# Graph attention with two rounds: the edges' mask in two buffers, first-round scaling on Pool, new orders on three engines

### What is the reference?

```python
def _gat(h, adj, W, a, out_features):
    Wh = jnp.matmul(h, W)
    Wh1 = jnp.matmul(Wh, a[:out_features])
    Wh2 = jnp.matmul(Wh, a[out_features:])
    e = Wh1 + jnp.swapaxes(Wh2, 1, 2)
    e = jax.nn.leaky_relu(e, negative_slope=ALPHA)
    scores = jnp.where(adj > 0, e, NEG)
    att = jax.nn.softmax(scores, axis=1)
    return jnp.matmul(att, Wh)
...
h = _gat(x, adj, W1, a1, Fout)
h = _gat(h, adj, W2, a2, W2.shape[1])
h = _layernorm(residual + h, g_ln1, b_ln1)
residual2 = h
ff = jnp.matmul(jax.nn.relu(jnp.matmul(h, w_ff1) + b_ff1), w_ff2) + b_ff2
return _layernorm(residual2 + ff, g_ln2, b_ln2)
```

### What does the change do?

The edges' mask gets two buffers, by the parity of the graph, and graph t's mask is made in step t behind the reciprocal of the first round of graph t-1, instead of in the middle of graph t's own first-round scores one step later. The loop's body therefore becomes two steps. The scaling of the first round's rows is one operation on Pool instead of four on VectorE. The sum `add_h` moves in among the first round's masks, the reciprocal of the second round moves behind its second mask, the OR over the codes (`see`) to the step's end and the norm's statistics ahead of the first round's reciprocal. TensorE's order becomes: spread row of round two, turns of h, codes and x, feed-forward, weights of x, turn of y, round two, round one, turn of n, spread row of round one (this was ahead of round one before). On ScalarE the copy of x moves behind the second round's exponentials, and the lowered row of round one to the start of the next step. In most helpers two or three waits change places, as in `keep_h`.

```diff
@@ -383,7 +383,7 @@
         xw_n = sb("xw_n", [P, C, D + 2])
         hw = sb("hw", [P, C, D + 2])
         hw_n = sb("hw_n", [P, C, D])
-        no_edge = sb("no_edge", [P, C, N], BF16)
+        no_edge = [sb(f"no_edge{k}", [P, C, N], BF16) for k in range(2)]
         att = [sb(f"att{k}", [P, C, N]) for k in range(2)]
         low = [sb(f"low{k}", [P, N]) for k in range(2)]
         least = [sb(f"least{k}", [P, C]) for k in range(2)]
...
@@ -453,10 +453,12 @@
             for t in range(4):
                 if t == 2:
                     eng.wait_ge(prep.late_loaded, 16 * len(prep.late_loads))
-                step(t, True, t >= 1, t >= 2, t >= 3, True)
-            with eng.Fori(4, B - 1) as t:
-                step(t, True, True, True, True, True)
-            step(B - 1, True, True, True, True, False)
+                step(t, t % 2, True, t >= 1, t >= 2, t >= 3, True)
+            with eng.Fori(2, B // 2 - 1) as half:
+                for k in range(2):
+                    step(2 * half + k, k, True, True, True, True, True)
+            step(B - 2, 0, True, True, True, True, True)
+            step(B - 1, 1, True, True, True, True, False)
 
         def encode(eng, b, chunks):
 
...
@@ -594,36 +596,31 @@
                                        start=(jc == 0), stop=(jc == C - 1))
                 mm.then_inc(hw_done, 1)
 
-            def step(t, begin, first, second, feed, more):
-                if begin:
-                    turn_x(t)
+            def step(t, par, begin, first, second, feed, more):
                 if second:
                     spread_row(1, t - 2)
                 if feed:
                     turn_h(t - 3)
                 if begin:
                     turn_codes(t)
+                    turn_x(t)
                 if feed:
-                    feed_up(t - 3, 0)
-                    feed_up(t - 3, 1)
+                    for f in range(FC):
+                        feed_up(t - 3, f)
+                    feed_down(t - 3)
                 if begin:
                     x_weights(t)
                 if feed:
-                    feed_up(t - 3, 2)
-                    feed_down(t - 3, (0,))
-                    feed_up(t - 3, 3)
-                    feed_down(t - 3, (1, 2, 3))
+                    turn_y(t - 3)
                 if second:
                     round_two(t - 2)
-                if feed:
-                    turn_y(t - 3)
-                if begin:
-                    spread_row(0, t)
                 if first:
                     pe.wait_ge(xw_ready, t + 1)
                     round_one(t - 1)
                 if feed:
                     turn_n(t - 3)
+                if begin:
+                    spread_row(0, t)
 
             def peaks(start, stop):
                 for n in range(start, stop):
...
@@ -691,38 +688,38 @@
 
         @block.scalar
         def _(act):
-            def step(t, begin, first, second, feed, more):
+            def step(t, par, begin, first, second, feed, more):
                 if isinstance(t, int) and t == 2:
                     prep.scalar_late(act)
-                if begin:
-                    act.wait_ge(x_turned, t + 1)
-                    act.wait_ge(xw_done, t)
-                    act.copy(x_t[:, :], turn[:, :]).then_inc(x_t_ready, 1)
                 if second:
                     lower(1, t - 2)
+                if first:
+                    lower(0, t - 1)
                 if feed:
                     keep_h(t - 3)
                 if begin:
                     act.wait_ge(code_turned, t + 1)
                     act.copy(codes[:, t, :, :], code_ps[:, :, :]).then_inc(codes_kept, 1)
-                for f in range(FC):
-                    if feed:
-                        hidden(t - 3, f)
+                if feed:
+                    hidden(t - 3, 0)
+                for f in range(C):
+                    if feed and f + 1 < FC:
+                        hidden(t - 3, f + 1)
                     if second:
-                        exps(1, t - 2, ((0,), (1,), (2, 3), ())[f])
+                        exps(1, t - 2, ((0,), (1, 2), (3,), ())[f])
+                if begin:
+                    act.wait_ge(xw_done, t)
+                    act.wait_ge(x_turned, t + 1)
+                    act.copy(x_t[:, :], turn[:, :]).then_inc(x_t_ready, 1)
                 if first:
                     exps(0, t - 1, range(C))
                 if begin:
+                    act.wait_ge(row_ready[0], t)
                     act.wait_ge(xw_done, t + 1)
                     both = pair[:, :, 0:2 * (D + 4)]
-                    act.copy(xw[:, t, :, :].rearrange("p (a c) d -> p a (c d)", a=2), both).then_inc(xw_ready, 1)
-                    act.wait_ge(row_ready[0], t)
                     act.copy(s1_own[:, :, :].rearrange("p (a c) o -> p a c o", a=2),
                              both.rearrange("p a (c d) -> p a c d", c=2)[:, :, :, D + 3:D + 4]).then_inc(s1_ready, 1)
-                    lower(0, t)
-                    act.wait_ge(xw_ready, t + 1)
-                    act.wait_ge(leaked[0], C * t)
-                    act.copy(s2_own[:, :], xw[:, t, :, D + 2]).then_inc(s2_ready, 1)
+                    act.copy(xw[:, t, :, :].rearrange("p (a c) d -> p a (c d)", a=2), both).then_inc(xw_ready, 1)
                 if feed:
                     rstds(1, t - 3)
                     centre(t - 3)
...
@@ -732,10 +729,15 @@
                     keep_hw(t - 1)
                 if feed:
                     keep_x(t - 3)
+                if begin:
+                    act.wait_ge(leaked[0], C * t)
+                    act.wait_ge(xw_ready, t + 1)
+                    act.copy(s2_own[:, :], xw[:, t, :, D + 2]).then_inc(s2_ready, 1)
 
             def tail():
 
                 lower(1, B - 2)
+                lower(0, B - 1)
                 keep_h(B - 3)
                 act.wait_ge(scaled[0], B - 1)
                 first_qk.first_part(act, pair[:, 0, :], 0, 0)
...
@@ -788,42 +790,42 @@
                 keep_x(B - 1)
 
             def keep_h(b):
-                act.wait_ge(h_turned, b + 1)
                 act.wait_ge(mid_done, FC * b)
                 act.wait_ge(summed[1], b)
+                act.wait_ge(h_turned, b + 1)
                 act.activation(h_t[:, :], out[:, :], ACT.Identity, bias=w["col"]["L0_gnn_b_ln1"],
                                scale=w["col"]["L0_gnn_g_ln1"]).then_inc(h_t_ready, 1)
 
             def keep_hw(b):
-                act.wait_ge(hw_done, b + 1)
                 if not (isinstance(b, int) and b == 0):
                     act.wait_ge(scaled[1], b)
+                act.wait_ge(hw_done, b + 1)
                 act.copy(hw[:, :, :].rearrange("p (a c) d -> p a (c d)", a=2),
                          pair[:, :, 0:2 * (D + 2)]).then_inc(hw_ready, 1)
 
             def keep_x(b):
+                act.wait_ge(summed[0], b + 1)
                 act.wait_ge(n_turned, b + 1)
-                act.wait_ge(summed[0], b + 1)
                 act.activation(xs[:, b, :, :].rearrange("p c d -> p (c d)"), mid[1][:, :], ACT.Identity,
                                bias=w["col"]["L0_gnn_b_ln2"], scale=w["col"]["L0_gnn_g_ln2"]).then_inc(x_kept, 1)
 
             def lower(k, b):
 
...
@@ -855,46 +857,39 @@
                 dve.scalar_tensor_tensor(out=att[k][:, c, :], in0=row[k][:, :], scalar=s2[:, c:c + 1], in1=low[k][:, :],
                                          op0=ALU.add, op1=ALU.min).then_inc(leaked[k], 1)
 
-            def mask(k, b, c):
+            def mask(k, b, par, c):
 
                 dve.wait_ge(leaked[k], C * b + c + 1)
                 settle(dve, w)
-                dve.tensor_tensor_reduce(att[k][:, c, :], att[k][:, c, :], no_edge[:, c, :], 1.0, HIGHEST,
+                dve.tensor_tensor_reduce(att[k][:, c, :], att[k][:, c, :], no_edge[par][:, c, :], 1.0, HIGHEST,
                                          ALU.add, ALU.min, least[k][:, c:c + 1]).then_inc(masked[k], 1)
 
-            def scores(k, b, s2, chunks, between=lambda: None):
+            def scores(k, b, par, s2, chunks, invert_other=lambda: None, add=lambda: None):
 
                 if 0 in chunks:
-                    dve.wait_ge(row_ready[k], b + 1)
-                    dve.wait_ge(low_ready[k], b + 1)
                     if k == 0:
                         dve.wait_ge(hw_done, b)
                         dve.wait_ge(s2_ready, b + 1)
+                        dve.wait_ge(edge_ready, b + 1)
                     else:
                         dve.wait_ge(round2_done, b)
                     dve.wait_ge(exp_ready[k], C * b)
+                    dve.wait_ge(row_ready[k], b + 1)
+                    dve.wait_ge(low_ready[k], b + 1)
                     leak(k, b, 0, s2)
                 for c in chunks:
                     if c + 1 < C:
                         leak(k, b, c + 1, s2)
-                    if c == 0:
-                        between()
-                        if k == 0:
-                            dve.wait_ge(edge_ready, b + 1)
```

(74 more changed lines are left out.)

### What does the profiler show before the change?

One profiled execution on the slowest core, in us unless ns is written; L12 is line 12 of the kernel. 1 busy time (PEld: TensorE's weight loads), 2 busy tenths in 40 slices (PEclk: granted clock), 3 DMA queues, 4 the chain that ended last, 5 costly groups with the idle time before them and its releaser, 6 DMA issues.

```text
span 1165.5 us, 21832 instructions
## 1 busy us (share of the span) xinstructions
PE 1067.7 (92%) x6087; PEld 513.7 (44%) x6087; DVE 940.0 (81%) x2342; ACT 734.0 (63%) x1339; POOL 602.8 (52%) x506
## 2 busy tenths in 40 slices
PE   4699999999998689999999999999999999999995
PEld 3566766766755223333333333333333333244442
DVE  2888888888897778888978888889788888748777
ACT  3477787787785455656665666566656665654442
POOL 3332322322302068788878887888788877700000
PEclk9799999999999889999999999999999999999998
DMA  4321131131105033314331433143314320000000
GB/s 150 128 101 63 54 108 54 54 108 54 54 24 150 3 114 105 94 45 119 102 88 45 117 104 91 40 117 104 92 40 117 104 78 2 1 10 28 36 36 36
DMA packets 49547, 86.55 MB, mean 74 GB/s; under 512 B 8919, under 2 KB 35927, under 8 KB 44378
## 3 DMA queue, kind: packets, MB, share of 16 engines
q1 hardware_dynamic: 46586, 85.59, 23.9%
q10 hardware_dynamic: 2912, 0.40, 0.2%
HBM read 52.12 MB, written 29.36 MB: 70 GB/s over the span
## 4 chain that ended last, share of the span: by engine, by line
PE 52%; DVE 5%; POOL 3%; issue 3%; ACT 2%; ACTq 0%; POOLq 0%; DVEq 0%
PE b_o_ps L1302 18%; PE b_peak L1260 9%; PE b_score L1275 7%; PE b_peak L1852 4%; PE b_score L1844 3%; POOL b_picked L1765 3%; PE b_misc L1323 2%; PE b_misc L1313 2%; DVE top L1577 1%; PE b_misc L1338 1%; PE b_peak L1844 1%; PE b_misc L1322 1%; PE b_misc L1333 1%; ACT b_o_t L1433 1%; PE b_score L1837 1%
## 5 line engine op out<-in xcount | busy, mean ns | idle before, releaser
L1577 DVE TENSOR_REDUCE top<-b_peak 128x1 f32<-128x512 f32 x488 | 320.2, 684 | 75.3 <-PE b_peak L1260 73.8
L1422 ACT ACTIVATE b_prob<-b_score 128x1024 f32<-128x1024 f32 x256 | 257.8, 1025 | 156.9 <-PE b_score L1275 111.5
L1765 POOL TENSOR_TENSOR b_picked<-b_prob,mask 128x512 f32<-128x512 f32 x192 | 233.9, 1238 | 61.7 <-ACT b_prob L1422 48.5
L1765 POOL TENSOR_TENSOR b_picked<-b_prob,b_mask 128x512 f32<-128x512 f32 x185 | 226.2, 1243 | 55.7 <-ACT b_prob L1422 45.3
L467 POOL TENSOR_SCALAR a_code<-a_adj_in 128x512 bf16<-128x512 int32 x64 | 72.2, 1129 | 95.1 <-DVE a_xw_n L896 66.1
L1062 POOL TENSOR_TENSOR a_hw_n<-a_hw,a_inv 128x512 f32<-128x512 f32 x16 | 23.3, 1456 | 175.8 <-DVE a_inv L889 168.7
L833 ACT ACTIVATE a_att<-a_att,a_least 128x512 f32<-128x512 f32 x128 | 91.8, 720 | 31.3 <-DVE a_least L862 31.3
L1260 PE MATMUL b_peak<-b_k_stack,b_q_stack 96*128 96x512 bf16 x256 | 98.4, 384 | 6.9 <-DVE top L1577 6.5
L1260 PE MATMUL b_peak<-shared 96*128 96x512 bf16 x232 | 90.3, 390 | 10.2 <-issue 6.2
L862 DVE CUSTOM_DVE_ANT_0 a_att<-a_att,a_no_edge 128x512 f32<-128x512 f32 x128 | 88.7, 710 | 2.7 <-issue 2.2
L583 PE MATMUL a_turn<-a_hw_n,a_att 128*128 128x128 f32 x512 | 62.4, 281 | 17.6 <-POOL a_hw_n L1062 17.6
(11 more groups left out here) (240 smaller groups left out, 2033.1 us busy)
## 6 DMA issues: line engine op xcount, KB each, us to landing
a_adj_in<-in_adj SPq DMA_DIRECT2D x16, 1024.0 KB, 5.3
scratch<-shared SPq DMA_DIRECT2D x32, 384.0 KB, 2.7
shared<-scratch SPq DMA_DIRECT2D x16, 768.0 KB, 6.5
scratch<-shared SPq DMA_DIRECT2D x32, 256.0 KB, 2.1
b_q_stack<-scratch SPq DMA_DIRECT2D x8, 768.0 KB, 5.5
b_k_stack<-scratch SPq DMA_DIRECT2D x8, 768.0 KB, 8.2
a_x_in<-in_x SPq DMA_DIRECT2D x16, 256.0 KB, 2.7
xs<-in_x SPq DMA_DIRECT2D x16, 256.0 KB, 5.4
```

The costliest lines, as they stand in the source:

```text
L1422: act.activation(prob[s % 2][:, 2 * u:2 * u + 2, :], score[u][:, :, :], ACT.Exp, scale=float(DH) ** -0.5).then_inc(sem("exp_ready"), 1)
L1577: dve.tensor_reduce(top[g][:, hh, c:c + 1], peak[hh % 2][:, :], AX.X, ALU.max, negate=True).then_inc(sem("peak_read"), 1)
L1765: pool.tensor_tensor(picked[(NR * s + rel) % 2][:, hh, :], prob[s % 2][:, hh, :], m, ALU.mult).then_inc(sem("picked_pool"), 1)
```

### What were the times without the change?

| | before |
|---|---|
| time, median of 3 runs | 1168.77 us (1168.24 to 1168.93) |
| the profiled execution's own time / its span | 1167.32 us / 1165.5 us |
| TensorE matmul busy, whole span | 1067.7 us (92%) |
| VectorE / ScalarE / Pool busy, whole span | 940.0 (81%) / 734.0 (63%) / 602.8 us (52%) |
| from 218 to 242 us (24 us of steady first stage): TensorE / VectorE / ScalarE / Pool busy | 22.38 / 21.23 / 19.16 / 5.99 us |
| granted TensorE clock there | 1.00 |

### Did it help?

New time over old: 0.9964, so close to no change.

The changed kernel took 1164.85 us (median, 1163.20 to 1166.81) against 1169.36 us of the kernel before beside it; the ratio is 0.9964, with a 95% interval of 0.9953 to 0.9976, so 0.36% or 4.2 us faster (the medians themselves are 4.5 us apart). Executions of one kernel lie up to 7 us apart here, and the profiled pair lies closer together than the medians: spans of 1165.5 and 1164.9 us. The profiled execution of the changed kernel, 1166.70 us, is one of its slowest, so what follows from the pair's start and end is of this pair; the pace in between is the steady part's.

A forecast was written before the change was run, and what follows sets the result against it. A loop tying TensorE, VectorE and ScalarE bounds the first stage at 21.53 us per graph. 13 x 0.2 = 2.6 us plus the tail's 1.21 us, taken as about 3 off 1168.8, gave 1165.8; predicted 1166, range 1157 to 1174 us.

The forecast's parts named there:

- The reciprocal 0.6 us earlier: First stage's loop: mask's 1.21 us leaves, norm's statistics (1.3 us) replace the OR (0.7 us); reciprocal starts about 0.6 us earlier.
- The scaling gives 0.65 us back: First-round row scaling goes from VectorE's 0.88 us to Pool, where a like operation takes 1.53 us: 0.65 us lost.
- its way to a slower kernel: Pool's scaling and VectorE's mask hold each other up: 0.4 us more per graph, 1174 us; slower by over 0.2%: 0.23.
- About 0.2 us from the copy and the rows: Behind the products: ScalarE's copy, freed from the norm, gains 0.3 us; TensorE's new row order leaves about 0.2 us.
- VectorE loses 0.88 us of work: Row scaling leaves VectorE: 0.88 us less work per graph there, off the loop.
- The 1.21 us that the last graph should save in the tail: After the last graph of the first stage, the mask's 1.21 us is saved once, beside the per-graph gain.

### Why was the prediction right, and which of its steps were not?

The direction and the size held: about 3 us off with 1166 us forecast, 4.2 us off with 1164.85 us measured. But the size is luck in part: the steady part gained over three times what was forecast (0.65 against 0.2 us per graph), and the start of the pipeline, which was not priced, took much of it back.

**Main cause.** In the steady part of the first stage a loop ties the engines: VectorE's scores of both rounds, the first round's reciprocal, the scaling of its rows, TensorE's products (3.82 us), ScalarE's copy of them, the next spread and lowered row, the next scores. One turn of it went from 21.51 to 20.86 us per graph, 0.65 us less, and it takes both halves of the change. With the edges' mask moved alone in the kernel before, a graph took 21.42 us and the kernel 0.9992 (0.9975 to 1.0009) of its time. With all the new orders and the scaling on Pool, but the mask still made among the first round's scores, a graph took 21.48 us and the kernel 1.0065 (1.0039 to 1.0090). Only together do they give 20.86 us: the mask's place is worth 0.62 us then, and the orders with the scaling on Pool 0.56 us.

The pieces of the loop show why. The mask moved alone lands ahead of the norm's statistics on VectorE, so ScalarE applies that norm (`centre`) later, and its copy of the first-round products starts 1.23 us after their end instead of 0.57 us. In both kernels with the new orders that is 0.09 us, and from the copy to the next scores it is 2.20 us instead of 2.69. But with the mask still among the scores, the statistics ahead of the reciprocal make it 0.63 us later, and the scaling on Pool adds 0.38 us, so that nothing is left. Taking the mask out of the scores then brings the reciprocal forward by 1.38 us, and the products follow it 0.69 us later, as Pool's scaling is slower beside the mask. Which of the new orders does how much no kernel here separates.

**The reciprocal 0.6 us earlier: right.** It came 13.10 - 12.35 = 0.75 us earlier in the loop.

**"The scaling gives 0.65 us back": mis-sized.** The prediction took Pool's 1.53 us of a like operation. It took 1.85 us, because the mask (226.86, 1.23 us) ran on VectorE beside it; reciprocal to products grew from 1.33 to 2.40 us, so 1.07 us. With the mask elsewhere the same operation took 1.06 us. The prediction named just this as its way to a slower kernel, at 0.4 us per graph and 1174 us. The collision is there and costs 0.8 us on Pool, but the kernel was still faster, as the next step held far more than was seen.

**"About 0.2 us from the copy and the rows": the step that failed.** From the end of the products to the next scores the loop had 0.57 + 2.69 = 3.26 us and now has 0.09 + 2.20 = 2.29 us: 0.97 us. The copy, wholly clear of the norm, gives 0.48 us where 0.3 was expected. Two things were not priced: the lowered row no longer stands behind the copy of x on ScalarE, and the waits of the scores are in another order. For the last there is a measure: the waits reordered in the kernel before (all but Pool's one) closed copy to scores from 2.69 to 2.42 us.

**"VectorE loses 0.88 us of work": true, and worth nothing.** With the four scalings back on VectorE in the changed kernel a graph took 20.82 us, the same. With the scaling on Pool, Pool's encoding runs later and meets VectorE's last step of the norm, which takes 2.58 us (231.82) where it took 1.11 us before:

```profile
232.33 1.11 DVE L920 TENSOR_SCALAR a_y<-a_y,a_mv,a_rstd 128x128 f32<-128x128 f32 x4 [0.82 <-ACT a_rstd L846]
```

From 100 to 310 us VectorE is busy for 195.58 us with the scaling on Pool and for 195.37 us with it on VectorE: what it gave up came back, most of it in that step of the norm, which takes 1.64 us with the scaling on VectorE. The kernel with the scaling on VectorE took 1169.98 us all the same, 5.1 us over the changed one; its trace shows 4.71 us of VectorE standing still at the start of the unchanged second stage, and that cause stays open.

**The sum and the tail.** The steps as worked out give 0.6 - 0.65 + 0.2 = 0.15 us per graph, taken as 0.2; and 2.6 + 1.21 us are 3.8 us, not 3, so the sum is 1165.0 us and not 1165.8. The 1.21 us that the last graph should save in the tail are not seen: from the thirteenth second-round scaling to the first product of the second stage the pair shows 102.34 us before (307.28 to 409.62) and 102.57 us after (306.49 to 409.06).

**The start of the pipeline was left out, and it took much of the gain.** The prediction counted 13 graphs and a tail. 0.65 us per graph over 13 graphs would be 8.5 us; 4.2 us arrived. In the profiled pair the first second-round scaling came 5.80 us later (55.54 against 49.74). TensorE now turns the codes ahead of x; the DMA queue loads the next x, and behind it the next adjacency matrix, only once x is turned (over at 15.85 us instead of 13.54); so that load was issued at 16.38 us instead of 14.08, Pool encoded graph 1 from 21.54 to 27.12 instead of 19.21 to 23.80, and ScalarE, which copies the codes and x of graph 1 ahead of graph 0's exponentials, started those 3.8 us later. With x turned first in the first two steps alone the kernel took 1161.72 us, 0.9940 (0.9921 to 0.9959) of before, at an unchanged pace of 20.88 us.

Counted from the first matmul of each execution, the first second-round scaling came after 40.08 us before and 45.92 us after, and after 41.04 us with x turned first: this order makes 4.9 of the 5.8 us. It came after 40.42 us with the waits reordered in the kernel before, 41.25 us with the mask moved alone, and 46.22 us with the scaling back on VectorE in the changed kernel. So neither the waits nor Pool's scaling delay the start, and the mask moved alone adds 1.2 us.

TensorE's clock goes along with the delay. The windows of the trace (busy us of TensorE's matmuls, its weight loads, VectorE, ScalarE and Pool, then the granted clock, DMA share and GB/s), before:

```profile
0.00:50.00 50.00, 23.35 (x134) 20.32 (x134) 24.87 (x51) 19.87 (x44) 16.12 (x22) 0.91 0.51 162
50.00:100.00 50.00, 45.92 (x300) 35.49 (x301) 43.49 (x126) 35.42 (x82) 15.37 (x16) 0.96 0.19 64
```

and after:

```profile
0.00:50.00 50.00, 18.58 (x126) 15.79 (x126) 24.21 (x38) 17.36 (x37) 17.98 (x22) 0.86 0.47 142
50.00:100.00 50.00, 42.94 (x265) 32.96 (x266) 43.22 (x112) 35.50 (x81) 17.01 (x16) 0.90 0.24 84
```

TensorE idles more and is granted less: 0.86 instead of 0.91, then 0.90 instead of 0.96 of 2.4 GHz, with stretches at half of it (1.2 GHz): from 20 to 25 us it had no matmul, and from 25 to 30 us the granted clock was 0.50 of full speed. The first graph's first-round products took 5.55 us instead of 4.70. But the clock is not what delays the start: with the waits reordered in the kernel before it was 0.74 over the first 50 us, and with x turned first 0.83, both under the changed kernel's 0.86, and both kernels were about 5 us faster to the first second-round scaling.

### What carries over to other kernels?

Where a loop over several engines sets the pace, follow a moved operation to whoever queues behind it at its new place: here the mask held up the norm's statistics there, and with them ScalarE's copy, and moving it was worth something only once these were reordered as well. Price the written-out first steps by themselves; an order that suits the steady state can hold back a load at the start, and putting only those steps back is cheap. And before work is moved between Pool and VectorE, look which operations it will meet there, and which of the two starts first.

### What did the runs show of the hardware?

- Pool's scaling (two float32 inputs) and VectorE's mask operation (two inputs in SBUF) do not share time evenly: who starts second pays. Pool 0.06 us behind: VectorE 0.69 us, Pool 1.54 us. Pool 0.02 us ahead: VectorE 1.57 us, Pool 1.04 us. In the same way Pool's first-round scaling took 1.85 us when it started 0.29 us behind VectorE's making of the edges' mask, and 1.06 us without it. Which of the first two it is was decided by the order of two waits on Pool, and it changed the kernel's pace from 21.33 to 22.03 us per graph. The Trainium skill, SBUF — State Buffer, section "Who interferes with whom", says that a VectorE instruction with two SBUF inputs contends with a Pool instruction that reads SBUF, that whichever issues first gets the shared pair of ports for its whole instruction while the other blocks, and that issue order decides who does. An estimate by that rule is VectorE's 0.69 us and Pool's 1.04 us less the 0.02 us, some 1.7 us; the trace with 1.57 us is near it.
- Putting the wait that ends last behind the others shortened one hand-over by 0.32 us: from the lowered row's end to the scores 0.43 us with two more waits behind it, 0.11 us with it last (232.10 + 0.61 to 232.82). All reordered waits but Pool's together brought 0.18 us per graph; what each of them brings was not tried.
- VectorE stood still for 4.71 us at the start of an unchanged stage in one kernel of eight; another with as many VectorE operations (2342) and the same two steps to a loop's body waited 0.59 us there, so it is not their number alone. The Trainium skill, Runtime: NRT & Kernel Launch, section "Instruction fetch mechanics", tells of stalls when a branch leads out of the instructions that have been fetched; no run here shows whether this is one.
